# Two attention layers in fp32: layer two from maxima and recomputed turned scores, layer one with copied negative scores

### What is the reference?

```python
# layer 0, per image: x is 128 channels x 1024 pixels
theta = theta_w @ x + theta_b; phi = phi_w @ x + phi_b; g = g_w @ x + g_b
scores = theta.T @ phi                       # 1024 x 1024
y = softmax(scores, axis=-1) @ g.T           # 1024 x 128, then *reshaped* to 128 x 1024
z = (1 - w) * x + w * (wz_w @ y + wz_b)
# layer 1, on z
q = Wq @ z + bq; k = Wk @ z + bk             # 16 x 1024
v = Wv @ z + bv                              # 128 x 1024
att = softmax(q.T @ k / 4, axis=-1)          # 1024 x 1024
out = gamma * (v @ att.T)
result = Wf @ concat([out, z]) + bf          # 128 x 1024
```

### What does the change do?

- Layer two: `q_op` and `k_op` get 128 rows, of which rows 64 to 127 are zero. Every pair's row scores (`s1`) now serve only for the maximum, which VectorE writes straight into `shift_cols`; there is no exponential of rows, no row sum and no logarithm. All four pairs are computed again, turned (`ls`), with minus the maximum in one extra row. The exponential goes unsplit to `pt`, and `pv1` uses it as full fp32 weights with `v_ext` moving: v with a column of ones, whose result is the row sum. VectorE takes the reciprocal and scales (`ev`); the product with f2 (`fo`) opens an accumulation, and a matmul with the identity (`ot`) turns the result into it. The filler products are gone.
- Layer one: `max0` subtracts u from the scores, copies them to SBUF and takes the minimum in one VectorE instruction (the scores are negated, since `a_neg` is minus theta's weight); the exponential reads the copy. A score bank is free after the maximum instead of after the exponential. Tiles 6 and 7 (the last pair) are not split: `pw` uses the turned probabilities as full fp32 weights.
- theta, g, z, qk and v are one full fp32 matmul in place of three split ones. g's parts are made on GpSimd. x comes in four blocks of 256 columns and its parts as well; score tiles 0 and 1 are computed in quarters. All engine orders are rewritten.

```diff
 def theta(p):
     pe.wait_ge(a_ready, 1)
-    pe.wait_ge(x_lo_ready, x_parts_up_to((p + 1) * PAIR))
+    pe.wait_ge(x_loaded[p], 16)
...
-    three(theta_bank(p), a_hi[:, :], a_lo[:, :], x_hi[:, pair(p)], x_lo[:, pair(p)]).then_inc(theta_made, 1)
+    nc.tensor.matmul(theta_bank(p), a_neg[:, :], x_raw[:, pair(p)], start=True, stop=True).then_inc(theta_made, 1)
 def s0(k, h):
     if h == 0 and k >= 2:
-        pe.wait_ge(probs_ready, k - 1)
+        pe.wait_ge(max_ready, k - 1)
...
 def max0(k):
+    dve.wait_ge(u_ready, k // 2 + 1)
     dve.wait_ge(scores_ready, k + 1)
-    nc.vector.tensor_reduce(neg_max[:, k:k + 1], scores[:, k % 2, :], AX.X, ALU.max, negate=True).then_inc(max_ready, 1)
+    if k >= 2:
+        dve.wait_ge(probs_ready, k - 1)
+    nc.vector.tensor_scalar(neg_scores[:, k % 2, :], scores[:, k % 2, :], u[:, k:k + 1], None, ALU.subtract, ALU.min,
+                            accum_out=neg_max[:, k:k + 1]).then_inc(max_ready, 1)
 def exp0(k):
-    act.wait_ge(bias_ready, k + 1)
+    act.wait_ge(max_ready, k + 1)
...
-    nc.scalar.activation(probs[:, k % 2, :], scores[:, k % 2, :], ACT.Exp, bias=exp_bias[:, k:k + 1],
+    nc.scalar.activation(probs[:, k % 2, :], neg_scores[:, k % 2, :], ACT.Exp, scale=-1.0, bias=neg_max[:, k:k + 1],
                          accum_out=row_sum[:, k:k + 1]).then_inc(probs_ready, 1)
+def copied_product(t, b):                                  # "pw"
...
+    for n in range(4 * b, 4 * b + 4):
+        last = nc.tensor.matmul(dst, pt[:, LAST % 2, n, tile(t % 2)], g_full[:, tile(n)], start=(n == 0), stop=(n == KT - 1))
...
-q_op, k_op = sb("q_op", [ROWS, N], f32r), sb("k_op", [ROWS, N], f32r)
+q_op, k_op = sb("q_op", [P, N], f32r), sb("k_op", [P, N], f32r)
 def s1(j, h):
...
-        pe.wait_ge(probs_ready, KT + j - 1)
+        pe.wait_ge(late_max_ready, j - 1)                  # j >= 2
...
     made = nc.tensor.matmul(scores[:, j % 2, half(h)], q_op[:, tile(j)], k_op[:, half(h)], start=True, stop=True)
 def max1(j):
+    dve.wait_ge(pads_zeroed, 3)
     dve.wait_ge(scores_ready, KT + j + 1)
-    nc.vector.tensor_reduce(neg_max[:, KT + j:KT + j + 1], scores[:, j % 2, :], AX.X, ALU.max, negate=True).then_inc(max_ready, 1)
+    nc.vector.tensor_reduce(shift_cols[:, j, SHIFT_ROW:SHIFT_ROW + 1], scores[:, j % 2, :], AX.X, ALU.max,
+                            negate=True).then_inc(late_max_ready, 1)
 def late_exp(b, c):
...
-    nc.scalar.activation(late_full[:, n % 4, :], trans[:, n % 2, :], ACT.Exp).then_inc(late_ready, 1)
+    nc.scalar.activation(pt[:, b % 2, 2 * c:2 * c + 2, :].rearrange("p n q -> p (n q)"), late_scores_bank(n),
+                         ACT.Exp).then_inc(late_ready, 1)
-def pv1(b, c):
+def pv1(b, i, c):
...
     for n in range(2 * c, 2 * c + 2):
-        nc.tensor.matmul(result1(b), v_hi[:, tile(n)], pt_hi[:, b % 2, n, :], start=(b < TURNED and n == 0), stop=False)
-        nc.tensor.matmul(result1(b), v_hi[:, tile(n)], pt_lo[:, b % 2, n, :], start=False, stop=False)
-        last = nc.tensor.matmul(result1(b), v_lo[:, tile(n)], pt_hi[:, b % 2, n, :], start=False, stop=(n == KT - 1))
+        last = nc.tensor.matmul(late_bank(i), pt[:, b % 2, n, tile(i)], v_ext[:, n, :], start=(n == 0), stop=(n == KT - 1))
...
+def f_part(b):                                             # "fo"
...
+    nc.tensor.matmul(result_bank(b), rest[:, W_F2:W_F2 + P], z_full[:, pair(b)], start=True, stop=False)
+def o_turn(b, i):                                          # "ot"
+    pe.wait_ge(o_ready, 2 * b + i + 1)
+    last = nc.tensor.matmul(result_bank(b)[:, tile(i)], o_turned[:, tile(2 * b + i)], ident[:, :], start=False, stop=(i == 1))
+def late_out(b, i):                                        # "ev", VectorE
+    t = 2 * b + i
+    dve.wait_ge(late_done, 2 * chunk(b, 0) + CHUNKS * (i + 1))
+    nc.vector.reciprocal(late_inv[:, t:t + 1], late_bank(i)[:, ONES:ONES + 1]).then_inc(late_inv_ready, 1)
+    dve.wait_ge(late_inv_ready, t + 1)
+    nc.vector.tensor_scalar(o_turned[:, tile(t)], late_bank(i)[:, 0:P], late_inv[:, t:t + 1], None, ALU.mult).then_inc(o_ready, 1)
```

More of the change, by code:

```diff
@@ L32 @@
 CHUNKS = 4
-G_COLS = P + 2
-X_CUTS = (0, PAIR, HALF, N)
-TURNED = 1
 LAST = PAIRS - 1
+ONES = P
 W_THETA, W_PHI, B_PHI, B_THETA = 0, P, 2 * P, 2 * P + 1
 HEAD_COLS = 2 * P + 2
-W_G, W_Z, W_Q, W_K, W_F2, W_F1, W_V, W_Z_ROWS = 0, P, 2 * P, 2 * P + CK, *(n * P + 2 * CK for n in range(2, 6))
-B_Z, B_V, B_F = (6 * P + 2 * CK + n for n in range(3))
-REST_COLS = 6 * P + 2 * CK + 3
+W_Z, W_Q, W_K, W_F2, W_F1, W_V, W_Z_ROWS = 0, P, P + CK, *(n * P + 2 * CK for n in range(1, 5))
+B_Z, B_V, B_F = (5 * P + 2 * CK + n for n in range(3))
+REST_COLS = 5 * P + 2 * CK + 3
 PE_ORDER = (
[11 rows of a table removed]
[12 rows of a table added]
 )
 ACT_ORDER = (
[7 rows of a table removed]
[5 rows of a table added]
 )
 DVE_ORDER = (
[8 rows of a table removed]
[5 rows of a table added]
 )
 POOL_ORDER = (
-    "res2, resl, wqk, late, shift 1, shift 2, shift 3"
+    "gs 0, wz, wqk, gs 1, gs 2, gs 3, res2"
 )
@@ L100, in group_of @@
         return "qk", LAST
-    if name in ("yT", "z") or name == "qk" and int(at[0]) < LAST:
+    if name in ("yT", "z") or name == "qk" and int(at[0]) < LAST or name == "pw" and at[1] == "0":
         return {"yT": "y"}.get(name, name), int(at[0])
@@ L106, with build @@
 GROUPS = [group_of(step) for step in PE_ORDER.split(",") if group_of(step)]
-ACT_LATE, DVE_LATE = steps_of(ACT_ORDER, "lh"), steps_of(DVE_ORDER, "lh")
-def build(nc, x_tiles, x_image, w_head, w_rest, qk_bias, g_bias, gates, out):
+ACT_COPIES, DVE_COPIES = steps_of(ACT_ORDER, "cp"), steps_of(DVE_ORDER, "cp")
+ACT_Y, DVE_Y = steps_of(ACT_ORDER, "ye"), steps_of(DVE_ORDER, "ye")
+ACT_V, DVE_V = steps_of(ACT_ORDER, "vd"), steps_of(DVE_ORDER, "vd")
+DVE_STEPS = [step.strip() for step in DVE_ORDER.split(",")]
+def build(nc, x_blocks, x_image, w_head, w_g, w_rest, qk_bias, g_bias, gates, out):
     f32, f32r = mybir.dt.float32, mybir.dt.float32r
@@ L224, in pair, with bank @@
             return slice(p * PAIR, (p + 1) * PAIR)
-        def x_part(c):
-            return slice(X_CUTS[c], X_CUTS[c + 1])
-        def x_parts_up_to(column):
-            return next(c for c, cut in enumerate(X_CUTS) if cut >= column)
+        def bank(name):
+            if name in ("A", "M"):
+                return {"A": accum, "M": misc}[name][:, :]
+            if name[0] == "T":
+                return trans[:, int(name[1]), :]
+            n = int(name[1])
+            return scores[:, n // 2, half(n % 2)]
@@ L239, in group_bank, with result_bank, at_of @@
+        def result_bank(b):
+            return bank("S0" if b % 2 == 0 else "S1")[:, 0:PAIR]
+        def at_of(group):
+            return GROUP_BANK.get(group, "M")
         def group_bank(group, columns=PAIR):
-            at = GROUP_BANK.get(group)
-            return misc[:, 0:columns] if at is None else scores[:, at[0], at[1] * HALF:at[1] * HALF + columns]
+            return bank(at_of(group))[:, 0:columns]
         def users(at):
-            return [group for group in GROUPS if GROUP_BANK.get(group) == at]
@@ L263, in hi_of @@
[L263 to L267 removed]
+            if kind == "pw":
+                return tile_ready(p)
+            keys_last = kind == "qk" and DVE_STEPS.index(f"k {p}") > DVE_STEPS.index(f"q {p}")
+            return {"setup": (setup_drained, 3), "y": (y_ready, p + 1), "z": (z_drained, p + 1),
+                    "qk": (keys_ready if keys_last else queries_ready, p + 1)}[kind]
@@ new lines, in tile_ready, with v_ready, copied @@
+        def tile_ready(t):
+            if (t,) in ACT_Y:
+                return y_act, ACT_Y.index((t,)) + 1
+            return y_dve, DVE_Y.index((t,)) + 1
+        def v_ready(p):
+            if (p,) in ACT_V:
+                return v_act, ACT_V.index((p,)) + 1
+            return v_dve, DVE_V.index((p,)) + 1
+        def copied(k, b):
+            if (k, b) in ACT_COPIES:
+                return copied_act, ACT_COPIES.index((k, b)) + 1
+            return copied_dve, DVE_COPIES.index((k, b)) + 1
@@ L387, in s0, with turn @@
                 if h == 0 and k >= 2:
-                    pe.wait_ge(probs_ready, k - 1)
+                    pe.wait_ge(max_ready, k - 1)
                 pe.wait_ge(theta_ready, k // 2 + 1)
-                pe.wait_ge(x_lo_ready, x_parts_up_to((h + 1) * HALF))
-                last = three(scores[:, k % 2, half(h)], theta_hi[:, tile(k)], theta_lo[:, tile(k)],
-                             x_hi[:, half(h)], x_lo[:, half(h)])
-                if h == 1:
+                if k < 2:
+                    pe.wait_ge(x_lo_ready, h + 1)
+                    at, ends = pair(h), h == PAIRS - 1
+                else:
+                    pe.wait_ge(x_lo_ready, 2 * (h + 1))
+                    at, ends = half(h), h == 1
+                last = three(scores[:, k % 2, at], theta_hi[:, tile(k)], theta_lo[:, tile(k)], x_hi[:, at], x_lo[:, at])
+                if ends:
                     last.then_inc(scores_ready, 1)
```

(177 more changed lines are left out.)

443 lines of the change are left out of this document (148 added, 295 removed), and 48 rows, old and new, of tables (ACT_ORDER, DVE_ORDER, PE_ORDER).

### What does the profiler show before the change?

The page is one execution under the profiler, slowest core; times in us unless marked ns, Lnnn a source line. Parts: engine busy times, 40 slices in busy tenths (PEclk is TensorE's granted clock), DMA queues, the critical chain, the costliest instruction groups (busy, mean ns, idle before and its releaser), DMA issues.

```text
span 90.9 us, 1584 instructions; the slowest of 8 cores (86.9 to 90.9 us)
## 1 busy us (share of the span) xinstructions
PE 84.7 (93%) x522; PEld 73.6 (81%) x522; DVE 64.5 (71%) x137; ACT 58.2 (64%) x119; POOL 12.0 (13%) x33
## 2 busy tenths in 40 slices
PE   5974999999999999999999999799999999999980
PEld 5964779889899889999999887559668878878970
DVE  2044388699997799895893989967377988769500
ACT  5225053698845896786664744881789969788710
POOL 6000069600021000008100000000020400300000
PEclk9999999999999999999999999855699999999999
DMA  1882600000000000000000000000000000030011
GB/s 40 142 203 87 229 31 0 0 0 0 0 11 0 0 0 4 0 7 0 0 0 0 0 7 0 0 0 0 0 0 0 0 0 0 7 115 0 0 58 58
DMA packets 1878, 2.27 MB, mean 25 GB/s; under 512 B 464, under 2 KB 1488, under 8 KB 1872
## 3 DMA queue, kind: packets, MB, share of 16 engines
q1 hardware_dynamic: 1872, 2.19, 8.7%
HBM read 1.66 MB, written 0.52 MB: 24 GB/s over the span
## 4 chain that ended last, share of the span: by engine, by line
PE 83%; DMA 6%; DVE 3%; ACT 2%; SPq 1%; issue 1%; ACTq 0%
PE trans L406 11%; PE scores L490 6%; PE scores L304 6%; DMA x_raw<-x_tiles_dram 6%; PE scores L306 6%; PE scores L305 6%; PE trans L515 5%; PE accum L416 4%; PE accum L417 4%; PE accum L418 4%; PE accum L322 4%; PE accum L541 3%; PE accum L542 2%; PE accum L543 2%; PE misc L541 2%; PE misc L304 2%
## 5 line engine op out<-in xcount | busy, mean ns | idle before, releaser
L738 DVE TENSOR_TENSOR pt_lo<-trans,pt_hi 128x512 fp32r<-128x512 f32 x20 | 13.6, 684 | 3.6 <-ACT pt_hi L586 3.6
L586 ACT ACTIVATE pt_hi<-trans 128x512 fp32r<-128x512 f32 x20 | 11.6, 596 | 7.0 <-PE trans L406 6.9
L406 PE MATMUL trans<-ident,probs 128*128 128x128 f32 x80 | 12.2, 293 | 0.2 <-DVE v_lo L775 0.2
L779 DVE TENSOR_REDUCE neg_max<-scores 128x1 f32<-128x1024 f32 x8 | 9.8, 1221 | 2.5 <-PE scores L490 2.3
L406 PEld LDWEIGHTS trans<-ident,probs 128*128 128x128 f32 x80 | 10.0, 150 | 1.5 <-issue 0.8
L723 DVE TENSOR_REDUCE neg_max<-scores 128x1 f32<-128x1024 f32 x8 | 9.8, 1224 | 1.6 <-PE scores L306 1.3
L578 ACT ACTIVATE probs<-scores,exp_bias 128x1024 f32<-128x1024 f32 x8 | 8.9, 1118 | 1.8 <-DVE exp_bias L729 1.7
L416 PE MATMUL accum<-pt_hi,g_hi 128*128 128x256 f32 x32 | 9.7, 303 | 0.0
L791 DVE TENSOR_TENSOR pt_lo<-late_full,pt_hi 128x512 fp32r<-128x512 f32 x12 | 8.1, 687 | 1.5 <-ACT pt_hi L646 1.4
L418 PE MATMUL accum<-pt_hi,g_lo 128*128 128x256 f32 x32 | 9.0, 282 | 0.0
L417 PE MATMUL accum<-pt_lo,g_hi 128*128 128x256 f32 x32 | 9.0, 282 | 0.0
(11 more groups left out here) (214 smaller groups left out, 211.3 us busy)
## 6 DMA issues: line engine op xcount, KB each, us to landing
residual<-x_image_dram SPq DMA_DIRECT2D x1, 512.0 KB, 7.9
out_dram<-o_sb SPq DMA_DIRECT2D x4, 128.0 KB, 1.7
rest<-w_rest_dram SPq DMA_DIRECT2D x1, 401.5 KB, 6.4
x_raw<-x_tiles_dram SPq DMA_DIRECT2D x2, 128.0 KB, 2.9
x_raw<-x_tiles_dram SPq DMA_DIRECT2D x1, 256.0 KB, 5.3
head<-w_head_dram SPq DMA_DIRECT2D x1, 129.0 KB, 2.2
g_bias_rows<-g_bias_dram SPq DMA_DIRECT2D x1, 64.0 KB, 7.1
gate<-gates_dram SPq DMA_DIRECT2D x1, 1.0 KB, 6.7
```

The lines of the kernel that those rows point to most:

```text
L406: last = nc.tensor.transpose(trans[:, bank, tile(n)], probs[:, k % 2, tile(4 * bank + n)], ident[:, :])
L586: nc.scalar.activation(pt_hi[:, p % 2, 4 * bank:4 * bank + 4, tile(i)], trans[:, bank, :].rearrange("p (n q) -> p n q", n=4), ACT.Copy).th ...
L738: nc.vector.tensor_tensor(pt_lo[at], trans[:, bank, :].rearrange("p (n q) -> p n q", n=4), f(pt_hi[at]), ALU.subtract).then_inc(pt_lo_read ...
```

### What were the times without the change?

| what | value |
|---|---|
| median of 3 runs | 93.33 us |
| the profiled execution: span of its slowest core (core 4) | 90.9 us |
| spans of all cores | 86.9 to 90.9 us |
| PE busy | 84.7 us (93%), 522 instructions |
| PEld busy | 73.6 us (81%) |
| DVE busy | 64.5 us (71%), 137 instructions |
| ACT busy | 58.2 us (64%), 119 instructions |
| POOL busy | 12.0 us (13%) |
| mean granted TensorE clock, core 4 | 0.962 |
| first layer-one score product starts | 9.23 us, after VectorE theta_lo |
| first layer-two score tile complete, start of its second half | 54.30 us |

### What did the forecast say?

TensorE was taken to bound the kernel, busy through nearly all of 54 to 88 us. The terms -3.4 -1.5 +0.8 -1 -0.4 were summed as -4.5 us, giving 88.8 us, range 86.2 to 92.2.

### Did it help?

Run time went down by 10.2%.

The changed kernel takes 83.27 us (83.01 to 83.62) against 93.37 (93.18 to 93.5) of the kernel before on the same chip: a ratio of 0.898, 95% interval 0.891 to 0.905. That is 10.1 us less; the forecast was 4.5 us less, and its range began at 86.2 us. The profiled execution has a span of 81.3 us on its slowest core, after 90.9. Ratios and their intervals are of the fast executions alone, while medians are of all of them, so a ratio can differ a little from the quotient of the medians beside it.

The account below looks back on a forecast made before the run.

Parts of the forecast that it names:

- clock of layer two: Layer two's row scores, 54 to 69 us: 128-row scores keep the clock full; 15 us at mean 0.77 give back about 3.4.
- the rest of layer two and the tail: Layer two: product changes about even, late pairs' shorter waits about -1.5 us, tail about +0.8 (reciprocal, scaling, turn).
- layer one, up to the first row scores: Layer one: earlier first score about -1 us; g weights, dropped row turn, against full products, about -0.4.
- Probabilities as weights: Layer two: 96 split products (11.5 us) become 64 full ones (14.1 us), +2.6; with other product changes about even.
- the shorter way through ScalarE and VectorE: Layer two: late pairs no longer wait for row exponentials, logarithms and low parts on VectorE, about -1.5 us.
- The other side: Clock falls while maxima idle TensorE and longer full-precision products run: 3.4 not gained, 2.5 lost, 94.7 us; slower 0.10.

### Why was the prediction right in its direction and wrong in its size?

**The main cause is the padding to 128 rows, and most of what it gives was missing from the sum.** Put alone into the kernel before, the padding took the time to 0.948 of before (86.6 us beside 91.95, some 5 us) and layer two from 39.3 to 32.7 us. Undone alone in the changed kernel, it made layer two 4.1 us longer (33.6 to 37.7) in an execution in which no clock fell; that execution took 87.69 us, and the four others 93.06 to 96.64.

The forecast was 4.5 us less. Its terms as written (3.4 and 1.5 less, 0.8 more, 1 and 0.4 less) add up to 5.5 less, so the stated 88.8 us was 1 us too high by arithmetic alone; 87.8 would have been too high as well. Against the slowest cores of the profiled executions, whose span went from 90.9 to 81.3 us, the terms come out like this:

| step | forecast, us | measured, us |
|---|---|---|
| clock of layer two | -3.4 | -3.0 |
| change of row count | none | -3.6 |
| the rest of layer two and the tail | -0.7 | +0.9 |
| layer one, up to the first row scores | -1.4 | -3.9 |
| sum | -5.5 | -9.6 |

- *The clock: right, and only part of it.* The prediction said that 128-row scores would keep TensorE's clock at full and give back 3.4 us of 15 us at a mean of 0.77. In layer two the clock stayed at 1.00 on all cores in every profiled run with 128 rows. With 64 rows it fell to 0.50 for about 7 us on seven of eight cores of the kernel before and on four of eight when only fillers were added, but on none in the profiled execution of the changed kernel with the padding undone. Cores of the same kernel with and without the fall differ by 3.0 us (39.3 and 36.3), so the size was about right too. TensorE was even less busy in the changed kernel's maxima stretch (4.67 of 6 us, against 6.47 of 7), so idle time alone did not bring the fall. The Trainium skill's page "TensorE: Matmul & The Clock Gate" (section "What's actually happening") says that the throttled state is the default and activity releases it; the traces agree with that at the start of the kernel (below).
- *The missing term: changes of row count.* The prediction priced products by columns alone, 0.12 us for a split product of 256, and gave the padding no effect at full clock. But a pair of 64-row products took 0.43 us on the chain where 128 rows take 0.24, and the product behind it 0.31 instead of 0.12. That is 0.4 us for each group, at a granted clock of 1.00, and such groups stood between split products all through layer two. Padding alone removed 3.6 us in this way (36.3 to 32.7), and undoing it in the changed kernel cost 4.1 (33.6 to 37.7). The rows were in the trace of the kernel before and were passed over. The Trainium skill's page "TensorEngine Tiling (Array Packing)" (section "Key Properties") says that a change of tiling mode drains TensorE. The 0.2 us ahead and behind agree with it; no run here isolated the drain from the wait for the weight load behind it.
- *Probabilities as weights: products priced about right, and no gain.* The prediction had the new products, late scores and turns about even with what they replace, 1.5 us won by the shorter way through ScalarE and VectorE, and 0.8 lost in the tail, a net gain of 0.7. With padding equal, layer two is 33.6 us in the changed kernel and 32.7 in the old one: a net loss of 0.9. VectorE is relieved from 13.7 busy us of 19 to 4.0 of 18, but late in the layer TensorE already set the pace once the padding was in (busy 12.58 of 13 us, VectorE 10.27). Earlier, where VectorE computes the maxima, it stayed nearly full either way (6.89 of 7 us with the padding alone, 5.74 of 6 in the changed kernel). The price of 0.22 us for 128 full-precision columns held (0.45 us for the four passes of two such products).
- *Layer one: mis-sized.* The forecast was 1.4 us; the first row scores came 3.3 us earlier in the mean and 3.9 on the latest core. The half-speed stretch was left out of the sum. On core 4 of the kernel before, 512-column products took 0.43 us until 17.5 us, with an idle stretch of 1.4 us ahead of the first score; in the changed kernel speed doubles by about 10.7 us on every core. Taking most fillers out of the changed kernel kept the half speed until 11.3 to 14.1 us and made its slowest core 1.6 us longer. Adding fillers to the kernel before gave 1.1 us on top of the padding (86.6 to 85.48); without the padding no gain in the time is clear (91.34 to 92.19 us beside 91.59 to 96.34), and the latest core's row scores came 1.1 us earlier. Fillers did not end the half speed on every core: one was at it until 13.7 us and one again from 12.8 to 16.3.
- *What stays open.* With padding and fillers both in, the kernel before is at 85.48 us, and its first row scores are still 2.7 us later than the changed kernel's (49.65 and 46.97). On its slowest core TensorE waits 2.3 us for theta's low part and 1.2 us for the first exponential; on its own slowest core the changed kernel has neither wait, but one of 0.3 us for the weights of theta. Moving ScalarE's step on the residual to a later place did not bring this back: row scores started 0.9 us later still, and the kernel took 86.72 us. Which of single full-precision products, earlier release of score banks and new orders earns the 2.7 us was not tried.
- *The other side.* The way to a slower kernel, a clock that falls while the longer full-precision products run, did not happen in the changed kernel: in its four executions no core has a mean clock under 0.979. With the padding undone, four of five executions have one to three cores at a mean clock of 0.89 to 0.91, and these cores took 91.0 to 94.6 us where the others took 83.7 to 85.6. These executions, of 93.06 to 96.64 us, fit this way and the 94.7 us named for it, but no profile shows where the clock fell.

### What carries over to other kernels?

A matmul's price is not its columns alone: look on the chain of waits at the products just behind the ones that use part of the array, and if they cost more than their neighbours, zero-pad the operands to the full array; here it was worth 3.6 us by itself and 3.0 more through the clock, for two memsets. In a short kernel, measure the spacing of the first products on every core, since the latest core sets the time, and fill the idle stretches ahead of the first real product; here that was worth 1.1 to 1.6 us. Split the trace at one shared instruction before giving a gain to a part of a rewrite: the rewritten layer two, for all that it freed VectorE, was 0.9 us longer than the old one with padding.

### What was not expected of the hardware?

- With 64-row products the clock fell to 0.50 on some cores and not on others in one and the same execution (0.51 on core 7 and 1.00 on core 3 from 57 to 64 us, in the kernel with fillers added), and layer two took one of two lengths, 39.1 to 39.4 us or 36.3 to 36.4.
- A core that had not yet reached full speed since the start stood in the rows with a granted clock of 1.00 while products took twice their later time; the granted clock alone would have hidden it. A core that had reached it and fell back stood there with 0.50 (core 1 with the padding alone, 8 to 18 us).
- The half speed of the start ended anywhere between 10.8 and 17.5 us on the eight cores of the kernel before, and by about 10.7 us on those of the changed kernel.
